# A fused decoder layer on one core: VectorE takes two chunks of absolute sums and its scan, maxima, probabilities and queries in another order; the first tile's gate by a whole silu

**Trace summary.** How to read it: one execution, slowest core, us unless ns; L and a number is a source line. 1 busy time by engine, 2 the same in 40 slices (tenths; PEclk the granted TensorE clock), 3 DMA queues, 4 the chain that set the end, 5 groups by cost and what they waited for, 6 DMA issues and landing times.

```text
span 284.8 us, 4154 instructions
## 1 busy us (share of the span) xinstructions
PE 271.3 (95%) x1474; PEld 197.7 (69%) x1486; DVE 206.7 (73%) x475; ACT 155.3 (55%) x245; POOL 107.9 (38%) x76
## 2 busy tenths in 40 slices
PE   6999999999999999899998999999998899999996
PEld 6689998999997694447566558647766547655454
DVE  2768869998976795614699797788784798645673
ACT  1557299920685332338454844754765753744761
POOL 1106650003002000018724783495197491733610
PEclk9999999999999999999999999999999999999999
DMA  6999991059159981538553135451736310001002
GB/s 237 393 375 419 319 417 60 1 166 387 38 167 348 355 283 44 200 106 274 145 206 104 11 132 175 139 143 37 263 117 217 95 48 0 0 0 39 1 1 76
DMA packets 23411, 46.58 MB, mean 164 GB/s; under 512 B 1354, under 2 KB 9802, under 8 KB 22366
## 3 DMA queue, kind: packets, MB, share of 16 engines
q1 hardware_dynamic: 23390, 46.31, 47.7%
HBM read 44.66 MB, written 1.64 MB: 163 GB/s over the span
## 4 chain that ended last, share of the span: by engine, by line
PE 56%; DVE 18%; DMA 7%; POOL 5%; SPq 4%; ACT 4%; issue 4%; DVEq 0%
PE bank L890 12%; PE bank L634 8%; DMA raw<-in_w_gateT 7%; PE bank L636 7%; PE bank L635 7%; PE bank L833 4%; POOL ctx_lo L585 3%; PE bank L951 3%; PE psS L799 2%; PE psS L634 2%; PE psS L635 2%; PE psS L636 2%; DVE w_gate L1483 2%; DVE scanT L1442 1%; PE bank L939 1%
## 5 line engine op out<-in xcount | busy, mean ns | idle before, releaser
L576 POOL TENSOR_TENSOR ctxT_lo<-ctxT_raw,ctxT_hi 128x1448 fp32r<-128x1448 f32 (+1 forms) x10 | 33.1, 3316 | 46.0 <-ACT ctxT_hi L1163 46.0
L585 POOL TENSOR_TENSOR ctx_lo<-ctx_raw,ctx_hi 128x1536 fp32r<-128x1536 f32 (+2 forms) x17 | 41.8, 2484 | 12.0 <-ACT ctx_hi L1170 12.0
L890 PE MATMUL bank<-w_up,h3T 128*128 128x512 bf16 x86 | 22.6, 379 | 0.1
L634 PE MATMUL bank<-hT_hi,w_lo 128*128 128x384 f32 (+1 forms) x64 | 22.5, 352 | 0.0
L890 PE MATMUL bank<-w_gate,h3T 128*128 128x512 bf16 x84 | 22.1, 379 | 0.2
L636 PE MATMUL bank<-hT_hi,w_hi 128*128 128x384 f32 (+1 forms) x64 | 22.0, 343 | 0.0
L635 PE MATMUL bank<-hT_lo,w_hi 128*128 128x384 f32 (+1 forms) x64 | 21.9, 342 | 0.0
L561 POOL TENSOR_SCALAR veps<-mv 128x3 f32<-128x3 f32 (+1 forms) x4 | 2.1, 519 | 50.0 <-DVE mv L1393 50.0
L569 POOL TENSOR_TENSOR w_lo<-w_raw,w_hi 128x512 fp32r<-128x512 f32 x9 | 12.4, 1401 | 19.1 <-ACT w_hi L1103 19.1
L1218 ACT ACTIVATE tt<-bank,col 128x512 f32<-128x512 f32 x17 | 11.6, 685 | 12.8 <-PE bank L890 11.7
L951 PE MATMUL bank<-w_down,hidT 128*128 128x512 bf16 x74 | 17.4, 379 | 0.8 <-ACT hidT L1264 0.5
(11 more groups left out here) (239 smaller groups left out, 752.9 us busy)
## 6 DMA issues: line engine op xcount, KB each, us to landing
ctx_raw<-in_ctx_rows SPq DMA_DIRECT2D x7, 1280.0 KB
ctxT_raw<-in_ctx_cols SPq DMA_DIRECT2D x7, 724.0 KB, 4.7
ctxT_raw<-in_ctx_cols SPq DMA_DIRECT2D x7, 720.0 KB, 8.9
raw<-in_w_gateT SPq DMA_DIRECT2D x1, 4096.0 KB, 20.2
raw<-in_w_downT SPq DMA_DIRECT2D x1, 4096.0 KB, 14.8
w_down<-in_w_upT SPq DMA_DIRECT2D x2, 1024.0 KB, 20.4
raw_rest<-in_w_upT SPq DMA_DIRECT2D x2, 1024.0 KB, 24.5
x<-in_x SPq DMA_DIRECT2D x2, 768.0 KB, 8.1
```

What stands on the lines that cost most here:

```text
L576: pool.tensor_tensor(ctxT_lo[:, :, t0:t1], ctxT_raw[:, :, t0:t1], as_f32(ctxT_hi[:, :, t0:t1]), ALU.subtract).then_inc(ctxT_ready[hf], 1)
L585: pool.tensor_tensor(ctx_lo[par][0:r, j0:j1, :], ctx_raw[par][0:r, j0:j1, :], as_f32(ctx_hi[0:r, j0:j1, :]), ALU.subtract).then_inc(ctx_re ...
L634: pe.matmul(dst, w_lo, x_hi, start=start, stop=False)
L890: mm = pe.matmul(gu_bank(f, c)[i][0:n, :], h3T[f % 2][:, k, 0:n], w[:, k, c * 512:(c + 1) * 512], start=(k == 0), stop=(k == KD - 1))
```

**Timings so far.**

- median of 3 runs: 286.74 us
- profiled execution, its own time: 286.76 us
- its span: 284.8 us, granted TensorE clock 1.00 in every stretch below
- busy over the span: TensorE 271.3 us (95%), VectorE 206.7 (73%), ScalarE 155.3 (55%), GpSimd 107.9 (38%)
- 34 to 72 us, recurrent unit: TensorE busy 36.80 of 38.00, VectorE 32.54, ScalarE 24.79
- 90 to 121 us, first attention batches: TensorE busy 29.50 of 31.00
- 134 to 162 us, first feed-forward tile: TensorE busy 26.16 of 28.00, VectorE 23.09
- 203 to 226 us, around the small tile: TensorE busy 20.88 of 23.00
- 162 to 203 us, tiles between: TensorE busy 40.84 of 41.00

**Task.**

```python
h = layernorm(x)                              # x: (8, 100, 512) f32
g, v, d = h @ Wg.T + bg, h @ Wv.T + bv, h @ Wd.T + bd
x = x + scan(a=0.001 + 0.998 * sigmoid(d), x=sigmoid(g) * tanh(v))   # h_t = a_t h_{t-1} + x_t, over the 100 rows
q, k, v = layernorm(x) @ Wq, ctx @ Wk, ctx @ Wv          # ctx: (8, 722, 512)
x = x + softmax(where(mask == 0, -inf, q @ k.T / sqrt(512))) @ v
h = layernorm(x)
quant(w) = clip(round(w * s), -1, 1) / s,  s = 1 / max(mean(|w|), 1e-5)      # w_gate, w_up: (2048, 512), w_down: (512, 2048)
act(t)   = clip(round(t * r), -128, 127) / r,  r = 127 / max(max(|t|, per row), 1e-5)
hid = silu(act(h) @ quant(w_gate).T) * (act(h) @ quant(w_up).T)
out = x + act(hid) @ quant(w_down).T
```

**Modification.** In the recurrent unit ScalarE no longer takes the absolute sum of chunk 0 of w_gate ahead of the tanh of step 1 (it takes chunks 0 and 1 after that tanh), and VectorE takes chunk 3 as well as chunk 2. In steps 2 and 5 VectorE moves a weight scale and a normalise behind the scan and its addition. For batch 1 the first half of the softmax maximum stands ahead of the low part of the output projection's weights, the second half right behind it. Tile 0 gets a whole silu on ScalarE (with a table change before and after it), so VectorE only multiplies; `cols_hi(4, 0)` and `q_lo(4)` stand earlier among its columns. The row minimum and the low part of the probabilities stand ahead of the aggregated mean for tile 0 and for the tile behind the small one. There, TensorE takes the small tile's down product ahead of the last three products of the tile before it, and the sum of its four groups ahead of the next scores.

```diff
-    ABS_AT = {0: [(0, 0)], 1: [(0, 1), (0, 3)], 2: [(1, 0), (1, 1)], 3: [(1, 2), (1, 3)]}
-    ABS_COUNT = [3, 7, 11]
+    ABS_AT = {1: [(0, 0), (0, 1)], 2: [(1, 0), (1, 1)], 3: [(1, 2), (1, 3)]}
+    ABS_COUNT = [2, 6, 10]
...
# TensorE, both(b, f), the tile behind the small one
                 if f - 1 == SMALL:
+                    down_small(bank[4])
                     down(f - 2, bank[5], KI - 3, KI)
-                    down_small(bank[4])
+                    sum_groups(bank[3])
...
                     scores(b + 1, 0)
                     turn_q3(f, True)
-                    sum_groups(bank[3])
...
# ScalarE
             q_hi(4)
+            table(ACT.Silu)
             copy_x2(0)
             cols_hi(3, 1)
             scale_y(2)
-            tanh_gate(0, 0, 0, first=True)
+            silu_gate(0, 0, 0)
             y_hi(2)
-            for c in range(1, NC):
-                tanh_gate(0, c, 0, first=True)
+            silu_gate(0, 1, 0)
             cols_hi(4, 0)
+            silu_gate(0, 2, 0)
+            silu_gate(0, 3, 0)
+            table(ACT.Exp)
             softmax(3)
...
# VectorE, recurrent unit
             for j in range(2 * KD - 1):
-                if j == KD + 1:
-                    dve.wait_ge(rstd_ready, 3)
-                    normalise(NT)
...
                 sru_scan(j)
                 if j == 0:
+                    weight_abs(0, 2)
                     rows_lo(SMALL)
                     normalise(SMALL + 2)
                     rows_lo(SMALL + 1)
                     normalise(SMALL + 3)
-                    weight_abs(0, 2)
+                    weight_abs(0, 3)
...
                 if j == 2:
-                    weight_scale(0)
                     add_scan(0)
                 if 2 <= j < 2 * KD - 2:
                     add_scan(j - 1)
+                if j == 2:
+                    weight_scale(0)
                 if j == KD + 1:
+                    dve.wait_ge(rstd_ready, 3)
+                    normalise(NT)
                     normalise(NT + 1)
                     add_scan(j)
...
# VectorE, attention and first tile
+            softmax_max(1, 0)
             dve.wait_ge(wx_hi_ready, 1)
             dve.tensor_tensor(wx_lo[:, :, :], wx_raw[:, :, :], as_f32(wx_hi[:, :, :]), ALU.subtract).then_inc(wx_ready, 1)
+            softmax_max(1, 1)
...
-            softmax_max(1, 0)
             y_lo(0, 0)
-            softmax_max(1, 1)
...
-            ln3_stats(0, 0)
+            ln3_sum(0, 0)
+            ln3_bn(0)
             p_lo(2)
+            ln3_low(0)
+            ln3_mean(0)
             softmax_inv(2)
             ln3_quant(0, 0)
             copy_q3(0)
             softmax_max(3, 0)
-            hidden(0, 0)
+            hidden_silu(0, 0)
             y_lo(2, 0)
-            hidden(0, 1)
+            q_lo(4)
+            hidden_silu(0, 1)
             y_lo(2, 1)
-            q_lo(4)
-            hidden(0, 2)
-            hidden(0, 3)
+            hidden_silu(0, 2)
+            hidden_silu(0, 3)
...
+            def hidden_silu(f, c):
+                n = ROWS[f]
+                hc = hid[0:n, c * 512:(c + 1) * 512]
+                dve.wait_ge(pg_ready, NC * f + c + 1)
+                dve.wait_ge(up_mm, NC * f + c + 1)
+                dve.tensor_tensor(hc, hc, gu_bank(f, c)[1][0:n, :], ALU.mult).then_inc(hid_ready, 1)
+                hidden_max(f, c)
...
# VectorE, both(b, f)
-                ln3_stats(f, f % 2)
-                p_lo(b)
+                ln3_sum(f, f % 2)
+                ln3_bn(f)
+                if f - 1 == SMALL:
+                    p_lo(b)
+                    ln3_low(f)
+                    ln3_mean(f)
+                else:
+                    ln3_mean(f)
+                    p_lo(b)
+                    ln3_low(f)
                 ln3_quant(f, f % 2)
```

More of the change, by code:

```diff
@@ L362, in decoder_layer @@
         PT_PARTS = ((0, P, 3), (3, P, TT - 4), (TT - 1, TR, 1))
+        SILU = (0, NT - 2, NT - 1)
         BY_POOL = [(NT - 2, 0), (NT - 2, 1), (NT - 2, 2), (NT - 2, 3), (NT - 1, 0), (NT - 1, 1)]
-        LAST_PART = (SMALL + 2, 2)
+        BY_VECTOR = [(SMALL + 2, 2)]
         tern = [w_gate, w_up, w_down]
@@ L580, in rows_lo @@
                 for n in parts:
-                    if (b, n) == LAST_PART:
+                    if (b, n) in BY_VECTOR:
                         continue
@@ L719, in weight_total @@
                 pe.wait_ge(wabs, ABS_COUNT[m])
-                pe.wait_ge(wabs_v, 1)
+                pe.wait_ge(wabs_v, 2)
                 pe.matmul(wall[m], ones[:, :], wsum[:, m, :], start=True, stop=True).then_inc(wall_ready, 1)
@@ L826, in pv @@
                     r, j0, j1 = ROW_PARTS[n]
-                    if (b, n) == LAST_PART:
-                        pe.wait_ge(ctx_ready_v, 1)
+                    if (b, n) in BY_VECTOR:
+                        pe.wait_ge(ctx_ready_v, BY_VECTOR.index((b, n)) + 1)
                     elif b >= WHOLE_PV:
-                        pe.wait_ge(ctx_ready, 3 * (b - WHOLE_PV) + n + (0 if b > LAST_PART[0] else 1))
+                        pe.wait_ge(ctx_ready, 3 * (b - WHOLE_PV) + n + 1 - (len(BY_VECTOR) if b > SMALL + 2 else 0))
                     for j in range(j0, j1):
@@ L1218, in tanh_gate, with table @@
                 act.activation(tt[c % 2][:, :], gu_bank(f, c)[0], ACT.Tanh, scale=sg[par]).then_inc(t_ready, NC if f == SMALL else 1)
+            def table(function):
+                act.activation(spare[:, :], eps[:, :], function).then_inc(passed_a, 1)
             def silu_gate(f, c, par):
@@ L1367, in _ @@
             y_hi(b)
-            act.activation(spare[:, :], eps[:, :], ACT.Silu).then_inc(passed_a, 1)
+            table(ACT.Silu)
             for c in range(NC):
@@ L1610, in ln3_stats @@
                 ln3_sum(f, par)
-                ln3_mean(f, par)
+                ln3_bn(f)
+                ln3_mean(f)
+                ln3_low(f)
             def ln3_sum(f, par):
@@ L1618, in ln3_sum, with ln3_bn, ln3_mean, ln3_low @@
                                          op0=ALU.add, op1=ALU.max, accum_out=top[0:n, :]).then_inc(x2_ready, 1)
-            def ln3_mean(f, par):
-                n, n0 = P, LN3 * f
+            def ln3_bn(f):
                 dve.wait_ge(x2_ready, f + 1)
-                dve.bn_stats(stats[0:n, 0, :], x2_bank(f)[0:n, :]).then_inc(ln3_step, 1)
-                dve.wait_ge(ln3_step, n0 + 1)
+                dve.bn_stats(stats[0:P, 0, :], x2_bank(f)[0:P, :]).then_inc(ln3_step, 1)
+            def ln3_mean(f):
+                dve.wait_ge(ln3_step, LN3 * f + 1)
                 dve.sem_inc(passed, 1)
-                dve.bn_aggr(mv[0:n, 0, :], stats[0:n, 0, :]).then_inc(mv3_ready, 1)
+                dve.bn_aggr(mv[0:P, 0, :], stats[0:P, 0, :]).then_inc(mv3_ready, 1)
+            def ln3_low(f):
+                dve.tensor_reduce(low[0:P, :], x2_bank(f)[0:P, :], AX.X, ALU.min).then_inc(ln3_step, 1)
             def ln3_quant(f, par):
@@ L1635, in ln3_reach @@
                 n, n0 = P, LN3 * f
-                dve.tensor_reduce(low[0:n, :], x2_bank(f)[0:n, :], AX.X, ALU.min).then_inc(ln3_step, 1)
                 dve.wait_ge(mv3_ready, f + 1)
@@ L1659, in ln3_round @@
                 dve.wait_ge(ln3_step, n0 + 8)
-                if f >= NT - 2:
+                if f in SILU:
                     dve.tensor_scalar(sg[par][0:n, :], fac[0:n, :], winv[0:n, 0:1], None, ALU.mult).then_inc(sg_ready, 1)
@@ L1680, in hidden @@
                 hc = hid[0:n, c * 512:(c + 1) * 512]
-                dve.wait_ge(t_ready, NC * f + c + 1)
+                dve.wait_ge(t_ready, NC * (f - 1) + c + 1)
                 dve.scalar_tensor_tensor(hc, tt[c % 2][0:n, :], 1.0, gu_bank(f, c)[0][0:n, :], ALU.add, ALU.mult).then_inc(pg_ready, 1)
@@ L1690, in hidden @@
                     hidden_max(f, (0, NC - 1)[c > 1])
+            def hidden_silu(f, c):
[5 more added lines that the diff above has]
+                hidden_max(f, c)
             def hidden_small(f):
                 n, hc = ROWS[f], hid[:, 0:512]
-                dve.wait_ge(t_ready, NC * f + NC)
+                dve.wait_ge(t_ready, NC * f)
                 dve.scalar_tensor_tensor(hc, tt[0][:, :], 1.0, gu_bank(f, 0)[0], ALU.add, ALU.mult).then_inc(pg_ready, NC)
@@ L1824, in both @@
                 if f == SMALL:
[L1825 to L1828, removed]
+                    for _, n in BY_VECTOR:
+                        r, j0, j1 = ROW_PARTS[n]
+                        dve.wait_ge(ctx_hi_ready, 3 * (b - WHOLE_PV) + n + 1)
+                        dve.tensor_tensor(ctx_lo[b % 2][0:r, j0:j1, :], ctx_raw[b % 2][0:r, j0:j1, :], as_f32(ctx_hi[0:r, j0:j1, :]),
+                                          ALU.subtract).then_inc(ctx_ready_v, 1)
                     hidden_small(f)
```

**Estimate beforehand.** TensorE bounds the kernel, busy 271.3 of 284.8 us, so only its idle times can be won: 0.9 + 1.0 + 1.0 + 0.5 = 3.4 us, carried to the end, gives 286.7 - 3.4 = 283.3 us, within 282.3 to 285.2.

**Effect.** The edit saved 1.5% of the run time.

The changed kernel takes 282.12 us (median of 4 runs, 281.99 to 282.68), against 286.77 us before: a ratio of 0.9848 with a 95% interval of 0.9827 to 0.9870. The ratio agrees with that of the means over all runs (282.23 and 286.58 us; one run of the kernel before took 285.97); the medians alone give 0.9838. The gain between the medians is 4.65 us, where 3.4 us was forecast. The profiled execution has a span of 280.3 us against 284.8.

A forecast was written before the change was run, and what follows sets the result against it.

The forecast's parts named there:

- The recurrent unit: Recurrent unit: TensorE idles 1.2 us of 38, 0.7 for VectorE's addition of a scan; VectorE comes last; expected gain 0.9 us.
- stand behind GpSimd: Recurrent unit, step 5: VectorE no longer stands behind GpSimd's rstd, 0.77 us.
- the second absolute sum: Recurrent unit: it costs VectorE 2.27 us, but fills its idle time of 3 us before step 1.
- The maximum of batch 1 ahead of the weights' remainder: Batch 1: batch 2's scores no longer wait for the first maximum behind the 2.29 us projection weights' remainder; gain 1.0 us.
- The first tile: First tile: VectorE loses four 0.69 us multiply-adds; waits of 0.5 and 0.3 go, earlier low parts give 0.2; 1.0 us.
- Both table loads: First tile: silu's load (1.28 us) falls into 3.46 us of ScalarE idling, exp's before a wait of 3 us.
- The small tile: Small tile: groups' sum fills TensorE's 1.1 us gap, VectorE's 0.5 us idling before the mean goes; gain 0.5 us.
- The other side: ScalarE blocks at sooner columns or table load delays, 1.3 us each; second absolute sum holds unit; 287.5 us; slower 0.03.

**Why the prediction was right in direction and too small in three of its four terms.**

The kernel went from 286.77 to 282.12 us, 4.65 us; 3.4 us was forecast. The median lies 0.18 us below the low end of the forecast's range, 282.3 to 285.2; by the ratio over all runs, 0.9848 of 286.74, it comes to 282.4, just inside. The main cause of the gain is what the forecast named: TensorE bounds the kernel, and the new orders of VectorE and ScalarE take away waits of TensorE at three places, which it carries to the end undiminished: by its records it idled 13.5 of 284.8 us before and 10.1 of 280.3 after, and the rest of the gain is overlap of matmuls that waits had broken. With each part put back alone, the kernel took 1.60 us more for the recurrent unit, 1.60 for the two maxima of batch 1, 1.05 for the first tile's gate and 0.37 for the small tile. The first two lost more than the change had won there (1.82 and 1.58 us by the traces, against 1.46 and 1.20): a transfer landed 0.35 us later beside TensorE's work, and VectorE made one late start of 0.39 us. The stretch between those parts, 46.7 us long, changed by 0.11 us, so nothing was given back.

**The recurrent unit: forecast 0.9 us, measured 1.49.** The mechanism was right in one half. The forecast took VectorE for the engine that comes last: its addition of a scan and its stand behind GpSimd, with the second absolute sum as a cost that fits into its idle time. The addition's wait went from 0.67 to 0.18 us, and the sum did fit. But at step 1 VectorE itself waited 3.24 us for ScalarE, which took a sum ahead of the tanh; without it the tanh starts at 34.48 us instead of 36.19, and the forecast had no term for that. With the absolute sums alone put back (ScalarE takes one ahead of the tanh of step 1, VectorE one instead of two), step 1 was 0.93 us longer, 13.10 against 12.17. With the normalise back ahead of scan 5 and the weight scale ahead of the additions as well, steps 2 to 6 were 0.80 us longer. The stand behind GpSimd, 0.77 us of VectorE's time, stood ahead of a wait of TensorE of only 0.18 us. The term also came out too small because it counted idle time alone: TensorE idled 0.34 + 0.85 us in those stretches of the kernel before and 0.00 + 0.21 in the changed one, 0.98 us less, and its busy time for the same matmuls also fell, from 12.50 to 12.17 us and from 25.84 to 25.69.

**The maximum of batch 1 ahead of the weights' remainder: forecast 1.0 us, measured 1.20.** The mechanism was right. The idle time of 0.99 us went, and the busy time of the stretch fell by 0.22 us. Matmuls in a stream overlap in the records, by 0.17 us at this very place (a group starts at 115.97 us, the record ahead of it ends at 116.14); behind a wait they don't. A wait of TensorE costs its idle row and this overlap. Of the 0.22 us this is 0.17; the group behind the wait also took 0.05 us more from its start to the next one's. With the maxima put back, the busy time of the stretch went back to 19.43 us, to the hundredth.

**The first tile: forecast 1.0 us, measured 1.35 with batch 2 (0.31 and 1.04).** The waits named, for the probabilities and for the rounded hidden rows, went; with the tanh put back they were there again, 0.5 and 0.3 us. Both table loads fell into idle time, as forecast: in the changed kernel ScalarE still waits 1.79 us behind the first and 1.62 us behind the second. What the forecast missed is who earned the gain. It put all on VectorE's four multiply-adds and took the columns placed ahead of the third silu only as a danger. With the silu kept and the columns and queries at their old places, the tile took 17.74 us: the silu alone is worth 0.60 us, and 0.44 more come when the places are added to it; the places without the silu were not run. Behind the fourth silu, the columns set GpSimd to work at 146.49 us, and it is still at it when VectorE rounds the hidden rows, which then takes 1.89 us instead of 1.29. With the tanh, the same rounding came so late (153.20 us in the kernel before) that GpSimd was done, at 152.81; a silu without the sooner columns would have walked into it. The 0.31 us of batch 2, for which the forecast had 0.2, fit the probabilities' low part standing ahead of the mean: TensorE's wait for it, 0.36 us, is gone from the stretch. No run took this alone.

**The small tile: forecast 0.5 us, measured 0.49, by luck.** The step was that VectorE's idle time of 0.5 us before the mean goes by the new order. With the old order put back, VectorE stood 0.15 us there and the stretch stayed at 18.98 us; only 0.15 us was lost by the trace (0.37 by the medians, whose runs overlap). So 0.35 us of this term is, by these traces, a late start of VectorE that the kernel before had and the other kernel with the same order had not; the stretch is as short in all seven other traces. What makes it is open, and one trace of each does not say how often it comes. That the groups' sum fills the gap before the scores is true (the wait of 1.1 us went), but the sum had covered VectorE's copy of the turned rows, and that wait came in its place, 0.6 us.

**The other side.** The forecast's way to a slower kernel was ScalarE blocked at the sooner columns, a table load on the path, or the recurrent unit held up by VectorE's second sum. ScalarE did not block at the sooner columns: it went from the second silu into them at 141.60 us with no idle time. Neither table load nor the second absolute sum held TensorE up: in step 1 of the changed kernel TensorE has no idle time at all (12.17 of 12.17 us).

**What to carry to other kernels.**

Where one engine is nearly gapless, the price of a wait is the difference between the starts of two instructions, not the idle row: compare start to start with a stretch that has no wait, and add the overlap that the idle row hides (here 0.2 us to a wait of 1 us). When an engine off the critical path is put earlier or later, look also at which long instruction of another engine it then runs beside. And an instruction that waits for a transfer, ahead of one that does not, hands the transfer's lateness to all behind it; its price changes from trace to trace (here 0.35 us at the same place).

**What the runs showed of the hardware.**

- GpSimd holds VectorE up at some instructions. The rounding of 128x2048 from f32 to int16, 1.29 us alone, took 1.89 us when it started 0.80 us before the end of a 128x1448 subtraction of GpSimd (whose own row is 3.33 us, against 3.28), and no row shows this as a wait: it stands in the duration. The Trainium skill, "SBUF — State Buffer", section "Who interferes with whom", states that VectorE in a mode that uses both ports (a `tensor_scalar` can be in one) and GpSimd take a shared pair of ports as an exclusive lock, the second to issue blocked until the first ends. By that rule it would have ended, as an estimate, at 149.82 + 1.29 = 151.11 us; the row ends at 150.91. With overlaps of 0.89 and 1.00 us in the kernel before, the rounding took 1.97 and 2.08 us: each time the overlap more, less 0.2 us. So the trace agrees with a block rather than a shared rate, up to these constant 0.2 us, which are open (GpSimd's spans are rough).
- VectorE twice started an instruction 0.35 to 0.39 us late, with nothing in the profile that it waited for: the mean behind the small tile in the kernel before, and the maximum of batch 1 in the kernel with the maxima put back. Each cost TensorE about as much (0.34 and 0.38 us). No such gap stands in the one other trace with the same order at that place. An effect of this size in a single stretch needs more than one kernel to be believed.
- A load of ScalarE's table took 1.28 us, and the next activation started 1.29 to 1.30 us after the start of the load.
